# Experts summed in PSUM, and the first groups' gating moved into the end of the attention

### What is the reference?

```python
x = _layernorm(x + _L0_attn_ref(x, ...))          # recurrence over 100 steps, 16 heads
x = _layernorm(x + _L0_xattn_ref(x, ctx_1024, ...))  # 16 heads of 8, softmax over 1444 positions
x = _layernorm(x + _L0_ffn_ref(x, ...))

def _L0_ffn_ref(x, gate_w, gate_b, w1, b1, w2, b2, w3, b3):
    probs = jax.nn.softmax(x @ gate_w.T + gate_b, axis=-1)   # 8 experts
    _, topi = jax.lax.top_k(probs, 2)
    cw = ...                                                 # the two weights, 0 elsewhere
    for e in range(8):
        h = jax.nn.relu(x @ w1[e] + b1[e])
        h = jax.nn.relu(h @ w2[e] + b2[e])
        h = h @ w3[e] + b3[e]
        out = out + cw[..., e:e + 1] * h
```

### Which lines change?

- The token's weight of an expert is now multiplied into the second layer's output (VectorE, SBUF), and the third layer has its weights stationary and 400 tokens moving; the eight experts and the bias are summed in one PSUM bank, as channels by tokens. VectorE adds the residual, and TensorE turns the sum back to tokens by channels with four transposes. For this the weights of a group are written to DRAM and read back spread over 128 partitions (1.6 MB a group).
- The experts are one straight stream of 64 instead of loops over groups; the gating of group n begins at a fixed place of the stream, half a group ahead.
- Statistics and normalisation of groups 0 and 1 lie between the last two attention batches; transposes, logits and weights of group 0 borrow ring entries of the last batch, and the bound for the branch is computed there too.
- The output of the last batch is computed behind the branch, its matmul after the second expert's first layer.
- The last layer norm is applied by ScalarE, out of PSUM.
- In the recurrence the second span's preparation moves from ahead of the first step to steps 0 to 5, and the turned result is stored by token and read with a stride.

```diff
-    TURN_AT.setdefault(max(2, int(2.42 * _k + 1.5)), []).append(EARLY + _k)
+    TURN_AT.setdefault(max(6, int(2.42 * _k + 1.5)), []).append(EARLY + _k)
 SUMS2_AT, NORM2_AT, KK2_AT = 23, 30, 32
+SUMS1_AT, NORM1_AT = 3, 5
...
+def prepared_at(n):
+
+    return E * (n - 1) - E // 2 if n > 1 else -3
...
+LENT = (T_OUT,)
+X2T_AT, LOGITS_AT, CWT_AT = 2, 4, 10
+LENT_LAST = (X2T_AT, LOGITS_AT, T_OUT, CWT_AT)
+STD_AT, GATE_AT = 9, 6
...
+            def load_weights(g):
+                return sp.dma_start(cwb[g % 2].rearrange("p e n -> p (e n)"),
+                                    cw_d[g:g + 1].rearrange("o e n -> o (e n)").broadcast_to([128, E * GT]))
+
+            def spread_weights(g):
+                sp.wait_ge(cwT_ready, g + 1)
+                sp.dma_start(cw_d[g], cwT[g % 2][:, :]).then_inc(cw_out, 16)
+                sp.wait_ge(cw_out, 16 * (g + 1))
+                if g >= 2:
+                    sp.wait_ge(h2_scaled, E * (g - 1))
+                load_weights(g).then_inc(cwb_in, 16)
+
+            spread_weights(0)
...
@@ output projection
-                nc.tensor.matmul(ps[:, u, 0:GT], wog[:], wkvT[:, g * GT:(g + 1) * GT], start=True, stop=True
+                nc.tensor.matmul(ps[:, u, 0:GT], wog[:], wkvT.rearrange("p (t b) -> p b t", b=B)[:, g * G:(g + 1) * G, :],
+                                 start=True, stop=True
...
@@ TensorE, attention
+                    if t == X2T_AT:
+                        bank_free(b, e)
+                        transposed(0, e % BANKS)
+                    if t == LOGITS_AT:
+                        bank_free(b, e)
+                        pe.wait_ge(kbound_ready, B)
+                        nc.tensor.matmul(ps[0:H, e % BANKS, 128:128 + B], headsel[:], kbound[:, :], start=True, stop=True
+                                         ).then_inc(bound_posted, 1)
+                        logits(0, e % BANKS)
+                    if t == CWT_AT:
+                        bank_free(b, e)
+                        pe.wait_ge(bound_taken, 1)
+                        nc.tensor.transpose(ps[0:1, e % BANKS, 0:H], top_bound[:, :], ident[0:H, 0:H]
+                                            ).then_inc(bound_posted, 1)
+                        weights_first(0, e % BANKS)
...
+            attention(B - 2, 0)
+            attention(B - 1, 1)
             for t in (KT - 2, KT - 1):
                 pv_tile(B - 1, 1, t)
-            pe.wait_ge(kbound_ready, B)
-            nc.tensor.matmul(ps[0:H, 0, 0:B], headsel[:], kbound[:, :], start=True, stop=True).then_inc(bound_posted, 1)
-            pe.wait_ge(bound_taken, 1)
-            nc.tensor.transpose(ps[0:1, 0, 64:64 + H], top_bound[:, :], ident[0:H, 0:H]).then_inc(bound_posted, 1)
-            post_out(B - 1, 2)
...
@@ TensorE, experts
+            def layer3(i):
+                g, e = i // E, i % E
+                y = ps[:, 6 + g % 2, 0:GT]
+                if e == 0:
+                    pe.wait_ge(cwT_ready, g + 1)
+                    if g == 1:
+                        pe.wait_ge(out_taken, B)
+                    if g >= 2:
+                        pe.wait_ge(out_ready, g - 1)
+                    passed(pe)
+                    nc.tensor.matmul(y, b3_s[:, :], cwT[g % 2][:, :], start=True, stop=False)
+                pe.wait_ge(h2_scaled, i + 1)
+                nc.tensor.matmul(y, wexp[2][:, e, :], h2[i % 3][:, :], start=False, stop=(e == E - 1)
+                                 ).then_inc(h3_posted, 1)
+
+            def tokens_last(g):
+                pe.wait_ge(yT_ready, g + 1)
                 for b in range(G):
+                    last = nc.tensor.transpose(ps[0:T, 6 + g % 2, b * C:(b + 1) * C], yT[g % 2][:, b * T:(b + 1) * T],
+                                               ident[:])
+                last.then_inc(y_posted, 1)
...
-            def layer3(g, u, e):
-                pe.wait_ge(h2_ready, g * E + e + 1)
-                pe.wait_ge(h3_used, g * E + e - 1 + 2)
-                for b in range(G):
-                    last = nc.tensor.matmul(ps[0:T, 6 + e % 2, b * C:(b + 1) * C], h2[e % 2][:, b * T:(b + 1) * T],
-                                            wexp[2][:, e, :], start=True, stop=True)
-                last.then_inc(h3_posted, 1)
...
+            for i in range(NI + 3):
+                if i < NI:
+                    layer1(i)
+                if i == 1:
+                    post_out(B - 1, ACC)
+                if 1 <= i <= NI:
+                    layer2(i - 1)
+                if i >= 3:
+                    layer3(i - 3)
+                for n in range(1, NG):
+                    at = i - prepared_at(n)
+                    if at == 8:
+                        weights_first(n)
+                for n in range(1, NG):
+                    at = i - prepared_at(n)
+                    if at == 3:
+                        transposed(n)
+                    if at == 5:
+                        logits(n)
+                if i >= E + 4 and i % E == 4:
+                    tokens_last(i // E - 1)
+            tokens_last(NG - 1)
...
@@ ScalarE
+                    if hi == 4 and isinstance(b, int):
+                        if b == B - 2 and t == STD_AT:
+                            std(PRE, 1)
+                            std(POST, 2)
+                        if final and t == GATE_AT:
+                            gate_exps(0)
...
+            for i in range(NI + 1):
+                if i < NI:
+                    relu1(i)
+                if i >= 1:
+                    relu2(i - 1)
+                for n in range(1, NG):
+                    at = i - prepared_at(n)
+                    if at == 1 and n > 1:
+                        stats_done += 1
+                        std(PRE, stats_done)
+                    if at == 6:
+                        gate_exps(n)
+                if i >= E + 5 and i % E == 5:
+                    stats_done += 1
+                    std(POST, stats_done)
+                if i >= E + 7 and i % E == 7:
+                    write_out(i // E - 1)
+            std(POST, stats_done + 1)
+            write_out(NG - 1)
...
@@ VectorE, recurrence
-                turns(5, 9)
                 kk_of(0)
-                sum_squares(1)
...
+                    if t == 0:
+                        turns(5, 7)
+                    if t == SUMS1_AT:
+                        sum_squares(1)
+                    if t == NORM1_AT:
                         norm(link, 1, False)
                         kk_of(1)
+                        turns(7, 9)
...
@@ VectorE, attention
+                    if final:
+                        copy_x2T(0, lent_entry(X2T_AT, LENT_LAST) % BANKS)
+                        bank = lent_entry(LOGITS_AT, LENT_LAST) % BANKS
+                        dve.wait_ge(bound_posted, 1)
+                        shift_logits(0, bank)
+                        V.tensor_reduce(top_bound[:, :], ps[0:H, bank, 128:128 + B], AX.X, ALU.max).then_inc(bound_taken, 1)
                     dve.wait_ge(out_posted, b)
-                    take_out(b - 1, OUT_BANK).then_inc(out_taken, 1)
+                    take_out(b - 1, lent_entry(T_OUT, LENT_LAST if final else LENT) % BANKS).then_inc(out_taken, 1)
+                    if final:
+                        top_two(0)
+                        gate_weights(0)
...
+            first_stats(0)
+            first_stats(1)
+            normalise(0)
+            normalise(1)
             attention(B - 1, 1, base2 - 1)
             base2 += n_b - 1
-            dve.wait_ge(bound_posted, 1)
-            V.tensor_reduce(top_bound[:, :], ps[0:H, 0, 0:B], AX.X, ALU.max).then_inc(bound_taken, 1)
-            dve.wait_ge(pv_done, NU * B)
-            copy_sums().then_inc(acc_copied, 1)
+            bank = lent_entry(CWT_AT, LENT_LAST) % BANKS
+            dve.wait_ge(bound_posted, 2)
+            copy_cwT(0, bank)
...
@@ VectorE, behind the branch
+            dve.wait_ge(pv_done, NU * B)
+            copy_sums().then_inc(acc_copied, 1)
+            dve.wait_ge(acc_copied, B)
+            quotients(last_link).then_inc(quotients_ready, 1)
+            dve.wait_ge(out_posted, B)
+            take_out(B - 1, ACC).then_inc(out_taken, 1)
+            dve.wait_ge(out_taken, B)
...
+            def scale(i):
+                g = i // E
+                dve.wait_ge(h2_ready, i + 1)
+                if i % E == 0:
+                    dve.wait_ge(cwb_in, 16 * (g + 1))
+                V.tensor_tensor(h2[i % 3][:, :], h2[i % 3][:, :], cwb[g % 2][:, i % E, :], ALU.mult).then_inc(h2_scaled, 1)
+
+            def add_residual(g):
+                dve.wait_ge(h3_posted, E * (g + 1))
+                if g >= 2:
+                    dve.wait_ge(y_posted, g - 1)
+                V.tensor_tensor(yT[g % 2][:, :], ps[:, 6 + g % 2, 0:GT], x2T[g % 3][:, :], ALU.add).then_inc(yT_ready, 1)
+
+            def last_stats(g):
+                dve.wait_ge(y_posted, g + 1)
+                if g:
+                    dve.wait_ge(out_ready, g)
```

(188 more changed lines are left out.)

333 lines of the change are left out of this document (134 added, 199 removed).

### Where does the old version spend its time?

How to read it: one execution, slowest core, us unless ns; L and a number is a source line. 1 busy time by engine, 2 the same in 40 slices (tenths; PEclk the granted TensorE clock), 3 DMA queues, 4 the chain that set the end, 5 groups by cost and what they waited for, 6 DMA issues and landing times.

```text
span 1160.3 us, 30825 instructions
## 1 busy us (share of the span) xinstructions
PE 1110.3 (96%) x11469; PEld 570.8 (49%) x11469; DVE 575.4 (50%) x1822; ACT 893.2 (77%) x1369; POOL 131.4 (11%) x215
## 2 busy tenths in 40 slices
PE   9879999977999999999999999999999997999997
PEld 5457766654334444444444444444444443777775
DVE  7999999997131221311312213113122122788886
ACT  4657666757898989989989899899898995556654
POOL 1253566632000000000000000000000000000000
PEclk9899999989899999999999999999999998999999
DMA  5588999960221221312212213122122110000000
GB/s 160 173 277 308 412 404 398 357 267 0 81 89 58 88 80 56 112 56 81 87 56 88 80 56 112 56 81 87 56 86 82 56 56 2 2 14 8 7 14 15
DMA packets 32320, 132.23 MB, mean 114 GB/s; under 512 B 4385, under 2 KB 11533, under 8 KB 32141
## 3 DMA queue, kind: packets, MB, share of 16 engines
q1 hardware_dynamic: 32268, 131.62, 31.8%
HBM read 78.00 MB, written 53.61 MB: 113 GB/s over the span
## 4 chain that ended last, share of the span: by engine, by line
PE 74%; POOL 10%; issue 7%; DVE 6%; ACT 1%; POOLq 0%; DMA 0%; DVEq 0%; SPq 0%; ACTq 0%
PE ps L640 31%; PE ps L654 27%; PE ps L793 5%; PE ps L781 4%; PE ps L786 4%; POOL x_all L1072 4%; POOL arena L1063 3%; POOL x_all L1063 3%; PE ps L636 1%; PE ps L774 1%; PE ps L759 1%; DVE arena L1118 0%; DVE arena L1378 0%; POOLq L1062 0%; DVE arena L1345 0%
## 5 line engine op out<-in xcount | busy, mean ns | idle before, releaser
L982 ACT ACTIVATE arena<-ps 128x400 f32<-128x400 f32 (+4 forms) x864 | 610.3, 761 | 66.3 <-PE ps L640 37.2
L640 PE MATMUL ps<-arena 32*128 32x400 f32 (+1 forms) x3072 | 384.2, 546 | 0.0
L654 PE MATMUL ps<-arena 128*18 128x200 f32 x6144 | 336.4, 336 | 0.2 <-ACT arena L982 0.2
L654 PEld LDWEIGHTS ps<-arena 128*18 128x18 f32 x6144 | 142.3, 97 | 262.4 <-issue 113.7
L1429 DVE COPY arena<-ps 128x400 f32<-128x400 f32 x32 | 18.4, 574 | 379.4 <-PE ps L654 379.4
L640 PEld LDWEIGHTS ps<-arena 32*128 32x128 f32 (+1 forms) x3072 | 126.9, 177 | 130.7 <-ACT arena L982 103.1
L552 PEld LDWEIGHTS ps<-wv_s,arena 128*128 128x128 f32 (+1 forms) x768 | 90.1, 190 | 23.4 <-DMA arena<-ctxT_dram 10.1
L552 PE MATMUL ps<-wv_s,arena 128*128 128x128 f32 (+1 forms) x768 | 98.5, 282 | 2.4 <-DMA arena<-ctxT_dram 1.6
L557 PE MATMUL ps<-arena,wk_s 128*128 128x482 f32 (+1 forms) x192 | 85.1, 578 | 0.0
L1631 DVE SCALAR_TENSOR_TENSOR arena<-ps,arena 100x128 f32<-100x128 f32 x256 | 71.7, 343 | 23.1 <-PE ps L793 21.1
L793 PEld LDWEIGHTS ps<-arena 128*100 128x100 f32 x512 | 62.6, 167 | 17.8 <-issue 9.5
(11 more groups left out here) (173 smaller groups left out, 967.5 us busy)
## 6 DMA issues: line engine op xcount, KB each, us to landing
arena<-v_d SPq DMA_DIRECT2D x30, 864.0 KB, 4.4
arena<-ctxT_dram SPq DMA_DIRECT2D x32, 722.0 KB, 9.5
arena<-k_d SPq DMA_DIRECT2D x30, 722.0 KB, 4.1
v_d<-arena SPq DMA_DIRECT2D x22, 864.0 KB, 10.7
k_d<-arena SPq DMA_DIRECT2D x22, 722.0 KB, 11.6
v_d<-x_all SPq DMA_DIRECT2D x10, 864.0 KB, 12.1
k_d<-x_all SPq DMA_DIRECT2D x10, 722.0 KB, 12.3
arena<-xT_b_dram SPq DMA_DIRECT2D x1, 1600.0 KB, 8.9
```

The source lines that it names most:

```text
L640: return nc.tensor.matmul(ps[0:m, bank, 0:4 * T], kT[u][lo:lo + 32, t * 128:t * 128 + m], qbd[u][lo:lo + 32, :, :], start=True, stop=True)
L654: last = nc.tensor.matmul(ps[32 * j:32 * j + 2 * VW, ACC, un * 200:un * 200 + 200], vst[u][0:m, t, c:c + 2 * VW], pexp[t % 3][0:m, o:o + 200],
L982: nc.scalar.activation(pexp[t % 3][0:m, 4 * T * lo:4 * T * hi].rearrange("p (a n) -> p a n", a=hi - lo), ps[0:m, bank:bank + hi - lo, 0:4 ...
```

### How long did it take before?

| | |
|---|---|
| time, median of 3 (range) | 1160.68 us (1160.34 to 1162.24) |
| profiled execution: time, span | 1162.07 us, 1160.3 us |
| granted TensorE clock, mean | 0.976 |
| busy over the span: TensorE, ScalarE, VectorE, GpSimd | 96%, 77%, 50%, 11% |
| from 320 to 900 us (attention): TensorE, ScalarE busy | 580.0, 523.8 us |
| from 1010 to 1145 us (experts): TensorE, VectorE, ScalarE busy | 134.95, 115.77, 81.20 us |
| from 980 to 1010 us: granted clock | 0.85 |
| from 1010 to 1145 us: granted clock | 1.00 |
| VectorE's idle time at 30.5 us, before the sum of squares of the recurrence, waiting for ScalarE | 2.13 us |

### Did it help?

Faster: a run takes 1.1% less time than it did.

| | before | after |
|---|---|---|
| time, median of 4 runs (range) | 1161.16 us (1160.34 to 1162.24) | 1148.62 us (1146.83 to 1150.03) |
| ratio after to before, 95% interval | | 0.9889 (0.987 to 0.9907) |
| profiled execution: time, span | 1162.07, 1160.3 us | 1150.03, 1148.2 us |
| from the start to the lent ring entry of the last batch but one (chain) | 940.45 us | 938.56 us |
| from there to the end of the last sums | 31.70 us | 38.38 us |

The time fell by 12.5 us. The five stretches of the two profiled executions differ by −1.9, +6.7, −5.1, −11.25 and −0.5 us, together the 12.1 us between the spans. So nearly all of it was gained in the experts, and the seam between attention and experts, taken whole (second and third stretch), became 1.5 us longer.

The account below looks back on a forecast made before the run. In the experts, TensorE's own time was taken to set the pace, without gaps. Gains of 7 (experts), 7 (seam) and 2 us (recurrence), 16 us from 1161.16, gave 1145 us, 8 times in 10 between 1134 and 1156.

Parts of the forecast that it names:

- the experts: Experts' stream: about 5 us with TensorE's wait for the gating, 12 without it; 7 us of gain counted.
- the seam between attention and experts: From the attention's last sums to the experts' first layer and its low clock: 7 us of gain expected.
- the recurrence: Recurrence's shorter head: some 2 us of gain, since VectorE stands 2.1 us for the squares there.
- the pace without waits: Experts: 19.4 us a group if nothing waits, from 20.89, by cheaper third layer and bias less turning the sum back.
- the wait in each group: Experts: TensorE stands about 1 us a group for the next group's gating, leaving 0.6 us of gain a group.
- half of the gap comes back: Seam: of the 11.7 us gap and about 2 us of low clock, half was expected back, 7 us.
- The two table loads inside the attention: Seam: named among the things that keep the rest of the gap, without a size of their own.
- The branch: Seam, behind the attention: named among the things that keep the rest of the gap, without a size of its own.
- The feared loss: Experts: a late 1.6 MB weight spread (8.9 us) costs some 3 us a group, giving 1166 us; slower had chance 0.08.
- The end of the kernel: Behind the experts: claimed to change little, with no term in the sum.

### Why was the prediction right, and where its terms were wrong?

The prediction was 1145 us (1134 to 1156) and faster; measured were 1148.6 us. The sum was 7 us from the experts, 7 from the seam between attention and experts, 2 from the recurrence, 16 in all; the profiled spans differ by 12.1 us. Two of the three terms were badly sized in opposite ways, by +4.3 and −8.5 us, so that the total came out within 4 us of the forecast is in part luck.

**Main cause: the experts' third layer costs TensorE less, 0.87 us before and 0.67 us after.** That is 64 × 0.20 = 12.8 us on an engine that is busy all the time there. The bias gives 0.18 us a group (1.04 to 0.86), turning the sum back to tokens takes 0.44, and a wait for the next group's weights 0.28; measured were 20.89 and 19.51 us a group, and 167.47 and 156.22 us for all experts, 11.25 us less. These terms make 1.06 of the 1.38 us a group. The other 0.3 us lie between first and second layers: from start to start in the timelines the eight first layers of a group took 5.71 us before and take 5.47 now, the second layers 5.55 and 5.46; why, no run shows. What in the new shape makes the third layer cheap was tried: with the same 400 tokens moved in four matmuls that each load 128 columns of weights the layer took 0.87 us again and the kernel 1159.8 us; with 100 columns loaded in each (28 of the 128 output channels are left out for this) it took 0.70 us and the kernel 1151.8 us. So in these shapes a matmul with a load of its own is as long as the larger of its load and its move. Before, four matmuls of 128 moved columns made 512; now there are 400 in one piece, and the load hides behind them. The Trainium skill, "TensorE: Matmul & The Clock Gate", section "Back-to-back issue gap", says that the spacing in a stream of pairs is set by the load and the matmul together; the three shapes agree. The Trainium skill, on the same page, section "LDWEIGHTS (loading the stationary operand)", gives columns / 1.2 ns for a load, an estimate of 83 and 107 ns for 100 and 128 columns. The runs show pairs 87.5 and 109 ns apart; the profile's records of single loads, which overlap with the matmuls, are longer than the page's figure, 167 and 190 ns, with the same 23 ns between them.

**Experts, 7 us forecast, 11.25 measured: the wait in each group was mis-sized.** I took the pace without waits at 19.4 us, close to the 19.51 measured, and then added about 1 us a group in which TensorE would stand for the gating's weights. The chain of exp, top two, residual, scaling and weights is there and ends in that wait, but the wait is 0.28 us. The 1 us was a count of the chain's pieces, and no row showed where in TensorE's stream they would meet it. There was a slip in the sum too: 20.89 − 19.4 − 1 leaves 0.5 us a group, 4 us of eight, where I wrote 0.6 and 5.

**Seam, 7 us forecast as a gain, a loss of 1.5 us measured: "half of the gap comes back" was the step that failed.** The prediction took the 11.7 us between last sums and first layer and some 2 us of low clock behind them, and expected half back. It put no price on two things that it named.
- The two table loads inside the attention. By their length they are 2 × 1.28 us; they cost 4.4 us. With the two square roots replaced by a function that needs no other table, nothing else changed, the kernel took 1144.25 us, and the stretch of the attention with the two roots 3.36 us in place of 7.80. ScalarE comes too late with the exps, TensorE stands 2.1 us, and then the granted clock is 0.55 of full for three microseconds (near the 1.2 GHz level), in which a set of 16 matmuls takes 1.54 us in place of 0.87. The rest of the attention's longer end, some 2.1 us, lies in the last batch, where the gating's moved matmuls take 1.73 us.
- The branch. It is one instruction on TensorE's queue. Before the change it took 3.38 us while TensorE waited for VectorE and ScalarE anyway; after it the crossing stands alone, 6.58 us between the last sums and the first layer, 6.41 of them the branch. Without the branch in TensorE's program the pause is gone, a wait of 1.43 us comes in its place, the granted clock stays at 1.00 (the 2.4 GHz level) where the first layer otherwise begins at 0.50 (1.2 GHz) as it did before, and the kernel took 1142.5 us. Of the 6.58 us, 2.7 come with the first group's spread of 1.6 MB, which fills the DMA engines at that moment: with the spread started behind the branch, a pause of 3.86 us is left, though the kernel's 1147.7 us are no clear gain. The DMA queues bear out that the branch waits for code: with the spread, no packet of instructions moves from 977 to 980 us, the first 3 us of the branch, and one starts 4.0 us after the branch; with the spread put off, one starts 1.2 us after it; and in both the branch ends some 2.4 us behind that start. The Trainium skill, "Runtime: NRT & Kernel Launch", section "Instruction fetch mechanics", says that a taken branch out of the fetched pages makes the sequencer fetch the target by DMA before it goes on, which agrees with both.

So the seam's gap of 11.7 us did shrink by 5.1 us, and the attention paid 6.7 us for it.

**Recurrence, 2 us forecast, 1.9 measured.** VectorE's 2.1 us of standing ahead of the first step are filled with steps; the attention reaches its last batch but one 1.9 us earlier. It wasn't tried alone, and the figure is loose: the five trial kernels, whose recurrence is the same, reach that place at 936.5 to 938.6 us in their profiles, 1.8 to 3.9 us earlier than the one profile of before.

**The feared loss didn't come.** The prediction's way to 1166 us was that each group's spread of the weights, at 8.9 us, would come late and hold up scaling, exp and TensorE by some 3 us a group. It landed in 6.3 us and VectorE's idle time ahead of the scaling, 39.0 us in all, was ended by ScalarE, not by the spread; the first spread alone did harm, at the branch. The end of the kernel changed by 0.5 us, as good as nothing, as forecast.

### What carries over to other kernels?

For short matmuls with a load of their own, count the larger of columns loaded and columns moved, and turn the product so that the long side moves: it paid 0.20 us in 0.87 a layer, though the result had to be transposed back. Work moved off a gap is free only where it goes in without stopping the engine that sets the pace: two table loads in the middle of a stream of exps cost 1.7 times their length. When the waits that hide a branch are taken away, price the branch itself (the trace has its duration on the engine's queue, 3.38 us before this change), and look what large transfer is under way as an engine crosses it: here it lengthened the pause by 2.7 us, though putting it off moved the kernel's time by no more than the noise.

### What did the runs show of the hardware that was not expected?

- The bias matmul, with 8 rows of weights and 400 columns moved, takes 0.86 us where 128 rows take 0.67; before, in four pieces of 128 columns, 1.04 against 0.87. The same 0.17 to 0.19 us more each time, and the layers just ahead of it and behind it take about 0.1 us more too (0.77 and 0.78 us from start to start). The load of its weights isn't longer: 182 ns, against 190 ns with 128 rows.
- A pause of 2.1 us in the attention was followed by three microseconds at a granted clock of 0.55; a wait of 1.43 us behind the attention, in the kernel without the branch, left it at 1.00.
- TensorE's branch took 3.38 us in the kernel before and 3.68 us with the spread behind it, and 6.28, 6.41, 6.48 and 7.39 us in the four profiles with the spread ahead of it. The pauses around it were 3.86 us with the spread behind, and 6.46, 6.58, 6.66 and 7.69 us with it ahead. The branch on the same flag took 0.08 us on VectorE and 0.06 us on ScalarE in each of these profiles.
